# A decoder megakernel's last stage and stage borders, rearranged: expert keys from unscaled tokens, base rows stored early with an adding transfer, owners in one load, one meeting per border

## The chip, the cores and the metric

One core of one Trainium2 chip. Times are device microseconds (us) of a whole execution; the profile's span runs from the first to the last instruction of one profiled execution. Lower is better.

## What is computed

Two decoder layers on x of shape (2, 512, 128), with a context of shape (2, 77, 128). Each layer is attention, cross-attention and a feed-forward block, each on a layer norm of x and added back to x. The part that changes most is the last block, a mixture of eight experts of which each token takes one, cut from the reference:

```python
def _L1_ffn_ref(hidden_states, gate_w, sh_gate, sh_up, sh_down, rt_gate, rt_up, rt_down):
    def _swiglu(x, wg, wu, wd):
        return jax.nn.silu(x @ wg) * (x @ wu) @ wd
    x = hidden_states.reshape(-1, h)              # 1024 tokens of 128
    logits = x @ gate_w                           # 8 experts
    top_val = jnp.max(logits, axis=-1, keepdims=True)
    top_id = jnp.argmax(logits, axis=-1)
    xs = x * jax.nn.sigmoid(top_val)
    g = jnp.einsum('th,ehi->eti', xs, rt_gate)    # inner width 256
    u = jnp.einsum('th,ehi->eti', xs, rt_up)
    y = jnp.einsum('eti,eih->eth', jax.nn.silu(g) * u, rt_down)
    routed = jnp.einsum('eth,te->th', y, jax.nn.one_hot(top_id, 8))
    return _swiglu(x, sh_gate, sh_up, sh_down) + routed
x = x + _L1_ffn_ref(_layernorm(x, axis=-1), ...)
```

## The kernel before

Six stages run one after the other, each a `Block` with a program for each engine: a recurrence, cross-attention 0, a feed-forward net with ternary weights, a delta rule (linear attention), cross-attention 1 and the experts. The residual x stays in SBUF as `s.x`, [128 features, 2 batches, 512 tokens], so a layer norm takes its mean by a matmul with `mean_weights` (L76), centres on VectorE (L83), squares on ScalarE (L89), sums the squares by matmuls (L97), takes the root (L104) and the inverse (L111), spreads the inverses over partitions by matmuls (L118) and multiplies (L129).

**Stage borders.** A block ends with a meeting of all engines. After the first three stages `end_stage` (L54) adds to it: GpSimd clears the semaphores of the stage, and all engines meet a second time. The TensorE program of most stages ends in `keep_warm` (L66): matmuls of a bf16 identity whose result nobody reads. Cross-attention 0 ends with the last two projections (L957, the last of them waits for GpSimd's division L611) and 6 of these; the ternary stage ends with 10, behind the last down projection (L1376).

**Delta rule.** ScalarE and VectorE build keys (j = 1), queries (j = 0) and values (j = 2): three taps each for keys and queries (L1662), tanh (L1559, L1561), the product (L1671), squares (L1563, L1565), then `root_beta` (L1567), and for keys, then queries: TensorE sums squares per head (L1854), ScalarE takes the root (L1571), VectorE the inverse (L1677), ScalarE widens it (L1574), TensorE spreads it over rows (L1867).

**Cross-attention 1.** On SyncE's DMA queue, 3 MB of expert weights and a blank table of 1080 KB that is stored to the scratch `sorted_rows` (L2025).

**Experts.** Four loads on SyncE's queue, the first `gate_w` (L2196). A whole layer norm, then on TensorE the logits from `xn` (L2386), the tokens turned to rows (L2391), shared unit 0 (L2400), the count of tokens ahead of each token per expert (L2418, L2421), shared units 1 to 3, and `base`: residual plus shared net for each batch (L2409, L2411), left in PSUM banks 4 and 5. Then TensorE reads 15 owners, the expert of each sorted slot of 128 tokens, by 15 `value_load`s (L2430). VectorE finds the expert of each token, scales the token rows by the score (L2314), works out slots (L2321 to L2332) and owners (L2334 to L2340), and does two products for each shared unit. GpSimd scatters the 8 tiles of token rows to `sorted_rows` by indirect DMA (L2235); SyncE waits for all of them and loads 15 slots in 4 groups (L2204). For each slot n: the transpose of its rows (L2440, by groups of 4), `gate_up` (L2448), tanh (L2267), two products on VectorE (L2356, L2358), `turn_inner` (L2467), a copy (L2274), `down` (L2457), a copy to `slot_out` (L2363) and an indirect scatter to the scratch `token_out` (L2240). TensorE's order is gate_up(n), a group's transposes, down(n - 2), turn_inner(n - 1). All downs write one bank: down(n) waits until slot n - 1 has been copied out:

```python
                def down(n):
                    pe.wait_ge(sem("inner_t_ready"), n + 1)
                    if n >= 1:
                        pe.wait_ge(sem("slot_out_ready"), n)
                    for j in range(I):
                        ins = mm(bank[:, 3, 0:P], inner_t[:, n % 2, j * P:(j + 1) * P],
```

When all scatters have landed, SyncE loads `token_out` back (L2208), VectorE adds the base (L2373), and SyncE stores the output (L2212).

## Time and profile before

| | us |
|---|---|
| median of 3 runs | 675.79 (670.03 to 678.5) |
| the profiled execution | 674.54 |
| its span | 672.8 |
| recurrence, up to | 40.7 |
| cross-attention 0 | 41.9 to 346.6 |
| ternary net | 347.9 to 402.2 |
| delta rule | 403.6 to 571.1 |
| cross-attention 1 | 571.3 to 588.6 |
| experts | 588.9 to 672.8 |

TensorE is busy for 588.7 us of the span (88%), VectorE 422.0, GpSimd 306.2, ScalarE 276.9. The share says little about a single stage: what each part of it is worth is read from the timeline there, from what an engine waited for and from when the next one started. In a timeline row the bracket is the engine's idle time before the row and what ended it; "PEq" there is TensorE's own sequencer, as at a meeting of the engines. The profiled execution is 1.7 us longer than its span.

### The profile page before, as it was taken

Reading aid. Unit: us, or ns where it says so; the run is one execution under the profiler, and the core shown is the slowest. Engines: PE = TensorE matmul, PEld = TensorE weight load, DVE = VectorE, ACT = ScalarE, POOL = GpSimd, SP = SyncE. Lnnn points to the kernel's source line nnn. Section 1 sums busy time; section 2 is a strip of 40 time slices with the busy share of each in tenths; the row PEclk is TensorE's granted clock in tenths of the full one; section 3 lists DMA queues with packets and bytes.
Section 4 is the critical chain, followed back from the end, with each engine's and each line's share of the span. In section 5 each row is a group of like instructions: output and inputs, shape, how many; then the busy total and the mean of one; then the engine's idle time right before and its main releaser. Section 6 shows DMA issues by size and latency. Waiting matters only on the chain. (4 is left out here: it accounts for less than half of the span.)

```text
span 672.8 us, 9237 instructions
## 1 busy us (share of the span) xinstructions
PE 588.7 (88%) x3358; PEld 325.7 (48%) x3358; DVE 422.0 (63%) x824; ACT 276.9 (41%) x473; POOL 306.2 (46%) x277
## 2 busy tenths in 40 slices
PE   5867989999998999999969759988999988987592
PEld 3644534444434344444326325565677666565251
DVE  6953655777655457777249873679999954435152
ACT  4112455455553355555323705664444311531241
POOL 5400208888882078888800004002999930014052
PEclk8897899999999999999969988889999997978696
DMA  8100000000000000000000000000000000801212
GB/s 208 24 1 1 1 0 1 1 1 1 1 0 1 0 1 2 1 1 1 1 0 1 0 0 1 0 1 0 1 0 2 0 2 3 253 25 42 61 37 86
DMA packets 18226, 12.85 MB, mean 19 GB/s; under 512 B 4555, under 2 KB 16789, under 8 KB 18181
## 3 DMA queue, kind: packets, MB, share of 16 engines
q1 hardware_dynamic: 15829, 9.99, 5.4%
q0 software_dynamic: 1120, 1.74, 0.8%
q10 hardware_dynamic: 1232, 0.53, 0.3%
q8 instruction: 27, 0.44, 0.3%
q14 instruction: 18, 0.15, 0.1%
HBM read 9.05 MB, written 3.20 MB: 18 GB/s over the span
## 5 line engine op out<-in xcount | busy, mean ns | idle before, releaser
L752 DVE TENSOR_REDUCE peaks<-bank 128x2 f32<-128x1024 f32 (+1 forms) x80 | 91.3, 1141 | 62.2 <-PE bank L883 49.7
L669 ACT ACTIVATE probs<-bank 128x1024 f32<-128x1024 f32 (+1 forms) x80 | 78.4, 1022 | 59.0 <-PE bank L923 48.8
L941 PE MATMUL bank<-probs,values 128*64 128x512 f32 (+1 forms) x320 | 78.8, 607 | 0.0
L598 POOL TENSOR_TENSOR prob_sums<-prob_sums,probs 128x1024 f32<-128x1024 f32 x32 | 75.7, 2365 | 6.5 <-ACT probs L669 5.0
L1509 POOL TENSOR_TENSOR dr_asked<-dr_state,queries 128x512 f32<-128x512 f32 x32 | 48.9, 1529 | 54.2 <-ACT dr_state L1615 53.9
L772 DVE RECIPROCAL sum_inverse<-squared 128x256 f32<-128x256 f32 x32 | 55.0, 1735 | 21.5 <-ACT squared L681 21.5
L595 POOL TENSOR_TENSOR prob_sums<-probs 128x1024 f32<-128x1024 f32 x16 | 38.0, 2378 | 58.9 <-ACT probs L669 58.9
L1615 ACT ACTIVATE dr_state<-bank 128x256 f32<-128x256 f32 x64 | 24.5, 383 | 47.7 <-DVE dr_padded L1732 39.7
L1898 PE MATMUL bank<-dr_xn,identity 128*128 128x256 f32 x128 | 41.3, 404 | 0.8 <-DVE dr_xn L1745 0.6
L1895 PE MATMUL bank<-dr_state,identity 128*128 128x256 f32 x128 | 39.0, 386 | 1.9 <-DVE queries L1715 1.0
L603 POOL TENSOR_TENSOR prob_sums<-prob_sums,probs 77x1024 f32<-77x1024 f32 x16 | 37.9, 2367 | 0.3
L941 PEld LDWEIGHTS bank<-probs,values 128*64 128x64 f32 (+1 forms) x320 | 18.9, 136 | 32.9 <-issue 32.3
L913 PE MATMUL bank<-queries_high,keys_high 64*128 64x512 f32 (+1 forms) x160 | 34.3, 426 | 0.2
L883 PE MATMUL bank<-keys_high,queries_high 64*128 64x512 f32 x128 | 31.7, 493 | 2.0 <-DVE peaks L752 2.0
L69 PE MATMUL bank<-identity 128*128 128x512 bf16 x107 | 32.4, 436 | 0.0
L913 PE MATMUL bank<-queries_high,keys_low 64*128 64x512 f32 (+1 forms) x160 | 31.5, 390 | 0.0
L913 PE MATMUL bank<-queries_low,keys_high 64*128 64x512 f32 (+1 forms) x160 | 31.5, 390 | 0.0
L118 PE MATMUL bank<-identity,deviation 128*128 128x128 f32 (+1 forms) x132 | 24.7, 363 | 6.8 <-DVE deviation L111 6.7
L1739 DVE TENSOR_REDUCE bank<-dr_padded 128x32 f32<-128x288 f32 x64 | 29.1, 455 | 1.1
L2240 POOL DMA_INDIRECT token_out<-slot_out,slot_rows x15 | 14.4, 958 | 31.1 <-DVE slot_out L2363 26.5
L1898 PEld LDWEIGHTS bank<-dr_xn,identity 128*128 128x128 f32 x128 | 20.2, 188 | 16.1 <-DVE dr_xn L1745 13.0
L1745 DVE TENSOR_TENSOR dr_xn<-bank,keys 128x256 f32<-128x256 f32 x64 | 26.8, 419 | 1.1
(436 smaller groups left out, 1175.4 us busy)
## 6 DMA issues: line engine op xcount, KB each, us to landing
sorted_rows<-blank_rows SPq DMA_DIRECT2D x1, 1080.0 KB, 13.5
x_wkv<-in_L_xattn_Wkv SPq DMA_DIRECT2D x2, 512.0 KB, 6.5
rt_in<-in_L_ffn_rt_gate SPq DMA_DIRECT2D x1, 1024.0 KB, 6.1
rt_in<-in_L_ffn_rt_up SPq DMA_DIRECT2D x1, 1024.0 KB, 8.6
slot_rows<-sorted_rows SPq DMA_DIRECT2D x3, 288.0 KB, 3.9
x_rows<-in_x ACTq DMA_DIRECT2D x1, 512.0 KB, 4.1
x_wq<-in_L_xattn_Wq SPq DMA_DIRECT2D x1, 512.0 KB, 4.0
x_wo<-in_L_xattn_Wo SPq DMA_DIRECT2D x1, 512.0 KB, 9.0
```

What stands on the lines that cost most here:

```text
L69: s.nc.tensor.matmul(s.bank[:, slot, :], s.identity16[:, :], s.identity16[:, :].rearrange("p (o n) -> p o n", o=1).to_broadcast([P, SEQ // ...
L595: s.pool(nc.gpsimd.tensor_tensor(total, probs[:, side, 0, :, :], probs[:, side, 1, :, :], ALU.add))
L598: s.pool(nc.gpsimd.tensor_tensor(total, total, probs[:, side, kt, :, :], ALU.add))
L603: nc.gpsimd.tensor_tensor(prob_sums[0:w, side, :, :], prob_sums[0:w, side, :, :], probs[0:w, side, KT - 1, :, :], ALU.add).then_inc(sem("p ...
L669: a(probs[0:w, n % 2, kt, :, :], bank[0:w, at:at + 2, :], ACT.Exp).then_inc(sem("probs_ready"), 1)
L752: v.tensor_reduce(target, source, AX.X, ALU.max).then_inc(sem("max_taken"), 1)
L772: v.reciprocal(inverse[:, n % 2, at], sum_rows[:, at]).then_inc(sem("sums_inverted"), 1)
L913: mm(bank[0:w, at0 + hh, :], rows[at, j, tile], columns[at, j, :], start=rows is keys_high and columns is queries_high, stop=False)
L941: ins = mm(bank[at, OUT, :], values[0:w, kt, j * P + hh * DH0:j * P + (hh + 1) * DH0], probs[0:w, n % 2, kt, hh, :], start=kt == 0, stop=k ...
L1509: g.tensor_tensor(asked[:, token % 2, :, :, :], S[:, (token + 1) % STEPS, :, :, :], queries8[:, :, :, token:token + 1].rearrange("p d i o ...
L1895: mm(out, s.identity[:, :], S[:, token % STEPS, halves[b], :, :].rearrange("p i k d -> p (i k d)"), start=True, stop=False)
L1898: mm(out, s.identity[:, :], update[:, halves[b], :, :].rearrange("p i k d -> p (i k d)"), start=False, stop=True).then_inc(sem(f"state_adv ...
```

## The change

It has six parts.

1. Borders: `end_stage` only remembers the semaphores. GpSimd clears them at the end of the next stage's program (`clear_finished`), and the second meeting goes. GpSimd's programs are written after the others for that; what it executes is otherwise the same.
2. `keep_warm`: at the end of cross-attention 0, 12 ahead of the last projection and 3 behind it in place of 6 behind; in the ternary net 5 ahead of the last down projection and 4 behind in place of 10 behind.
3. Delta rule: keys first on ScalarE and VectorE. The keys' tanh goes ahead of beta's, the keys' product and square ahead of the queries' last two taps, the keys' root ahead of `root_beta`. Four single `keep_warm` matmuls are added: one within each of the two sums (L1854) and one within each of the two spreads of rows (L1867).
4. Cross-attention 1: a second store of blank rows, 960 KB, to the part of `token_out` that takes empty rows; GpSimd waits for it before its first scatter.
5. Experts, front: VectorE centres first; logits and token rows come from `centered` (unscaled), so the choice of expert needs no inverse. Inverses, score and rows follow; ScalarE scales the rows, 8 activations of 128x128, with a factor of score times inverse. The batches go in the order (1, 0). The owners are read by one `load` of 15 registers, ahead of the second `base`. `base` is copied to SBUF and stored to the output at once; 8 `keep_warm` follow the last `base`.
6. Experts, slots and end: groups of 3, 4, 4, 4 slots; downs go round banks 3, 4, 5, so down(n) waits for the copy of slot n - 3. At the end GpSimd waits for the scatters and issues one transfer that adds `token_out` to the output in DRAM.

```diff
     def end_stage(self):
...
-        self.nc.clear_and_free_semaphores([self.semaphores.pop(name) for name in own])
-        self.nc.all_engine_barrier()
+        assert not self.finished
+        self.finished = [self.semaphores.pop(name) for name in own]
+
+    def clear_finished(self):
+
+        self.nc.clear_and_free_semaphores(self.finished)
+        self.finished = []
...
-                project_out(BATCH - 1, range(PAIRS - 2, PAIRS))
-                keep_warm(s, 6, 0)
-
+                project_out(BATCH - 1, range(PAIRS - 2, PAIRS - 1))
+                keep_warm(s, 12, 0)
+                project_out(BATCH - 1, range(PAIRS - 1, PAIRS))
+                keep_warm(s, 3, 0)
...
+                        if b == 1 and j == J - 1:
+                            keep_warm(s, 5, 2)
                         pe.wait_ge(sem("q2_ready"), J * b + j + 1)
...
-                keep_warm(s, 10, 2)
+                keep_warm(s, 4, 2)
...
+                half_tanh(0, 1)
+                for b in range(BATCH):
+                    act.wait_ge(sem("dr_projected"), 6 + b + 1)
+                    a(root_beta[:, b, :], bank[:, 6 + b, :], ACT.Tanh, scale=0.5).then_inc(sem("beta_tanh"), 1)
+                square(0, 1)
+                half_tanh(1, 0)
...
+                square(1, 0)
+                root_lengths(0)
+                act.wait_ge(sem("beta_tanh"), 2)
+                a(root_beta[:, :, :], root_beta[:, :, :], ACT.Sqrt, scale=0.5, bias=half[:, :]
+                  ).then_inc(sem("beta_ready"), 1)
+                widen_lengths(0)
+                root_lengths(1)
+                widen_lengths(1)
...
+                sp.dma_start(s.token_out[TOK:, :].rearrange("(n p) d -> p n d", p=P), s.blank[:, :, 0:P]
+                             ).then_inc(sem("empty_stored"), 16)
...
-                sp.wait_ge(sem("routed_scattered"), 16 * SLOTS)
-                for b in range(BATCH):
-                    sp.dma_start(returned[:, 4 * b:4 * b + 4, :], s.token_out[b * SEQ:(b + 1) * SEQ, :].rearrange(
-                        "(n p) d -> p n d", p=P)).then_inc(sem(f"returned_{b}"), 16)
...
+                for n, b in enumerate(BATCHES):
+                    sp.wait_ge(sem("base_rows_ready"), n + 1)
+                    sp.dma_start(out[b].rearrange("(n p) d -> p n d", p=P), base_rows[:, 4 * b:4 * b + 4, :]
+                                 ).then_inc(sem("base_stored"), 16)
+                sp.wait_ge(sem("stored"), 16)
...
+                pool.wait_ge(sem("base_stored"), 16 * BATCH)
+                pool.wait_ge(sem("routed_scattered"), 16 * SLOTS)
+                g.dma_start(out.rearrange("b (p n) d -> (b p) (n d)", p=P // BATCH),
+                            s.token_out[0:TOK, :].rearrange("(p n) d -> p (n d)", p=P), accum_op=ALU.add, max_dma_last_dim=4096
+                            ).then_inc(sem("stored"), 16)
...
+                for t in range(TILES):
+                    act.wait_ge(sem("tokens_turned"), t // 4 + 1)
+                    a(token_rows[:, t, 0:P], bank[:, 4 + t // 4, (t % 4) * P:(t % 4 + 1) * P], ACT.Copy,
+                      scale=factor[:, t, :]).then_inc(sem("token_rows_ready"), 1)
...
+                for n, b in enumerate(BATCHES):
+                    norm_mean(s, pe, k0 + n, s.x[:, b, :])
+                keep_warm(s, 2, 7)
                 pe.wait_ge(sem("moe_gate_loaded"), 16)
-                for b in range(BATCH):
-                    pe.wait_ge(sem("xn_ready"), xn0 + b + 1)
+                for m, b in enumerate(BATCHES):
+                    pe.wait_ge(sem("ln_centered"), k0 + m - s.uncentered + 1)
...
+                for b in range(BATCH):
+                    norm_variance(s, pe, k0 + b, SEQ)
...
+                def load_owners():
+                    kept = [pe.alloc_register(f"owner_{n}") for n in range(SLOTS)]
+                    pe.wait_ge(sem("owners_ready"), 1)
+                    pe.load(kept, owner_index[0:1, 0:SLOTS])
+                    return [pe.snap(register, min_val=0, max_val=EXPERTS - 1) for register in kept]
...
+                for n in range(I + 1):
                     shared_unit(n)
-                base(0)
-                base(1).then_inc(sem("base_ready"), 1)
-                pe.wait_ge(sem("owners_ready"), 1)
-                owners = [pe.value_load(owner_index[0:1, n:n + 1], min_val=0, max_val=EXPERTS - 1)
-                          for n in range(SLOTS)]
+                pe.wait_ge(sem("shared_ready"), I)
+                base(BATCHES[0])
+                shared_unit(I + 1)
+                owners = load_owners()
+                pe.wait_ge(sem("shared_ready"), 2 * I)
+                base(BATCHES[1])
+                keep_warm(s, 8, 7)
...
-                    if n >= 1:
-                        pe.wait_ge(sem("slot_out_ready"), n)
+                    if n == 1:
+                        pe.wait_ge(sem("base_rows_ready"), BATCH)
+                    if n >= 3:
+                        pe.wait_ge(sem("slot_out_ready"), n - 2)
                     for j in range(I):
-                        ins = mm(bank[:, 3, 0:P], inner_t[:, n % 2, j * P:(j + 1) * P],
+                        ins = mm(result(n), inner_t[:, n % 2, j * P:(j + 1) * P],
```

## Rows read from the trace of the kernel before

**Rows 1.** Page, part 2: granted TensorE clock in 40 slices of the span, in tenths.

```profile
PEclk8897899999999999999969988889999997978696
```

**Rows 2.** Timeline 40 to 46: start, duration (us), engine, line, operation, count, idle before.

```profile
40.00 0.69 DVE L449 COPY residual<-bank 128x512 f32<-128x512 f32 x1 [1.90 <-PE bank L495]
...
41.94 0.15 POOL L580 MEMSET x_ones<- 128x64 f32 x1 [15.24 <-POOLq L60]
```

**Rows 3.** Timeline 333 to 356: cross-attention's end and the ternary stage's start.

```profile
342.00 2.07 PE L957 MATMUL bank<-values,x_wo 128*128 128x512 f32 x2 [4.38 <-POOL values L611]
...
344.12 0.69 DVE L776 TENSOR_TENSOR residual<-residual,bank 128x512 f32<-128x512 f32 x1 [3.51 <-PE bank L957]
...
347.92 3.54 PE L76 MATMUL bank<-residual,mean_weights 128*128 128x512 f32 x4 [1.28 <-PEq L60]
```

**Rows 4.** Timeline 392 to 440: the ternary stage's end and the delta rule's start.

```profile
398.30 3.88 PE L69 MATMUL bank<-identity 128*128 128x512 bf16 x10
...
399.22 0.69 DVE L1268 TENSOR_TENSOR residual<-residual,token_unscale 128x512 f32<-128x512 f32 x1
...
403.60 0.63 PE L1826 MATMUL bank<-identity,dr_w_rows 128*128 128x128 f32 x4 [1.42 <-PEq L60]
...
404.32 1.98 PE L76 MATMUL bank<-residual,mean_weights 128*128 128x512 f32 x4
```

**Rows 5.** Timeline 561 to 583: a stage border with one meeting alone.

```profile
571.37 0.52 PE L2090 MATMUL bank<-identity,x_w_rows 128*128 128x128 f32 x3 [0.30 <-PEq L1467]
```

**Rows 6.** Timeline 429 to 440 again: the delta rule's lengths.

```profile
432.50 1.15 ACT L1567 ACTIVATE root_beta<-root_beta,dr_half 128x1024 f32<-128x1024 f32 x1
432.54 2.97 PE L1854 MATMUL bank<-head_sum,dr_tanh 128*128 128x16 f32 x16
433.56 0.26 ACT L1571 ACTIVATE lengths<-bank 128x128 f32<-128x128 f32 x1
```

**Rows 7.** Tile gate_w: its load (ns), first and last start, time to landing.

```profile
L2196 SPq DMA_DIRECT2D gate_w<-in_L_ffn_gate_w x1: 341/341/341, 588.9 to 588.9; - x1
...
DMA to landing us min/median/max: 3.7/3.7/3.7
```

**Rows 8.** Timeline 583 to 634: the experts stage up to the first sorted slot.

```profile
593.11 3.28 PE L97 MATMUL bank<-mean_weights,squared 128*128 128x1 f32 x16 [1.78 <-ACT squared L89]
...
606.01 0.17 DVE L2321 TENSOR_SCALAR filled_tiles<-bank 128x8 f32<-128x8 f32 x1 [0.68 <-PE bank L2421]
...
608.74 1.14 POOL L2235 DMA_INDIRECT sorted_rows<-token_rows,token_slot_index  x1 [17.56 <-DVE token_rows L2314]
...
610.90 2.07 PE L2400 MATMUL bank<-moe_xn,sh_gate 128*128 128x512 f32 x2 [3.11 <-DVE shared_inner L2348]
...
629.45 1.09 PE L2440 MATMUL bank<-identity,slot_rows 128*128 128x128 f32 x4 [8.00 <-issue]
```

**Rows 9.** Chain of work that ended last: start, duration (us), what.

```profile
617.77 2.89 DMA sorted_rows<-token_rows,token_slot_index
...
620.68 3.14 DMA slot_rows<-sorted_rows
623.82 5.62 issue
...
640.58 0.22 PE bank L2467 x2
640.79 0.86 PE bank L2448 x2
...
642.09 0.45 PE bank L2457 x4
...
656.24 0.71 PE bank L2457 x4
...
663.22 2.22 DMA token_out<-slot_out,slot_rows
```

**Rows 10.** DMA issues: engine, count, KB each, median us to landing.

```profile
sorted_rows<-blank_rows SPq DMA_DIRECT2D x1, 1080.0 KB, 13.5
...
b_first<-in_L_attn_B_re POOLq DMA_DIRECT2D x2, 16.0 KB, 3.8
```

430 lines of the change are left out of this document (221 added, 209 removed).

## The prediction

> **What bounds the kernel now.** I read the clock row of the page first [rows 1]: TensorE is mostly granted its high level (2.4 GHz), with stretches at the low one (1.2 GHz, half) in slice 21 (0.6), slices 24 to 27 (0.8) and the last seven (0.6 to 0.9). Then the timeline at each place that the diff touches, reading starts and the bracket: who was idle, for how long, and who ended it. Last the chain of waits, which covers the experts stage only.
>
> At the first border VectorE's last row ends at 40.69 and the next stage starts at 41.94: 1.25 us [rows 2]. At the second, the last projection waited 4.38 us for GpSimd and ran at the low level (342.00 to 343.9); VectorE is done at 344.81, but the stage ends with TensorE's warming matmuls, 1.28 us before 347.92, that is at 346.64 [rows 3]. At the third, VectorE is done at 399.91, and ten warming matmuls hold the stage until 402.18, 1.42 us before 403.60 [rows 4]. A border with one meeting alone costs 0.30 us [rows 5]. So two of the three borders are set by work that nobody reads.
>
> In the delta rule the keys' root (433.56) starts only when root_beta has ended (433.65 by its row), while TensorE has just begun the queries' sums [rows 6].
>
> The experts stage is a serial chain: gate weights, norm, choice, slots, eight scatters, one load, then 15 slots, then the way out. Gate weights land 3.7 us after their issue, at 592.6 [rows 7]. The first scatter starts at 608.74, and TensorE, ready at 621.45, starts the first sorted slot at 629.45 after 8.00 us that the profile calls issue: these are the 15 owner reads, 0.53 us each [rows 8]. The chain shows how much counts: sorted rows have landed at 623.82, and 5.62 us of issue follow [rows 9].
>
> **The change, step by step.**
>
> *Borders.* A border of 1.25, 1.28 and 1.42 us becomes one of 0.30 [rows 2 to 5]: 0.95 + 0.98 + 1.12 = 3.05 us. The clears move to GpSimd's queue behind its last work. In cross-attention 0 that is the division which the last projection waits for, so a clear (at most the 0.95 removed) runs beside 1.7 us or more of projection, addition and warming; in the other two stages GpSimd is done early. Without that cover it would give back 0.95 once.
>
> *Warming at the ends.* Second border: the 12 matmuls start at 337.62 when TensorE has nothing to do. One takes 0.215 us at the high level, an estimate: half of some 0.43 at the low one, where ten took 3.88 with the clock rising at their end [rows 4]. So 12 take 2.6 us and end at 340.2, leaving 1.8 us of the 4.38. At the high level the last projection takes some 1.05 in place of 1.9, so VectorE ends near 343.9 and three warmings near 343.8: 346.64 becomes 343.9, 2.7 us. If the clock falls all the same, TensorE ends near 345.3: 1.3 us. I take 2.7. The next stage then starts warm or nearly so: its four mean matmuls took 3.54 us, and 1.98 in a stage that started high [rows 3, 4]. VectorE has other work first; I count half of the 1.56: 0.8. Third border: 10 behind become 4 behind, which end at 398.46 + 4 x 0.43 = 400.2 at worst, beside VectorE's 399.91: 2.1 us. The 5 put ahead need at most 2.15 us in a gap of 2.1. Together 5.6, bounds 3.4 and 6.6.
>
> *Delta rule, keys first.* The root no longer waits for root_beta (1.15) and its table load is moved with it, so the keys' inverse and widening come 1.2 to 1.4 earlier. TensorE must have done the queries' sums (2.97, partly at the low level) before it can use them [rows 6]: if that binds, nothing is gained; if the four added warmings keep it at the high level, some 1.5 more. I take 1.4, bounds 0 and 2.9.
>
> *Second blank store.* 960 KB behind the 1080 KB that took 13.5 us to land [rows 10]. At this stage's rate, 4.1 MB (3 MB of weights and the first store) landed in 15 us, some 280 GB/s, so it lands about 3.5 us behind the first store's 587.5, near 591; with another full 13.5 it would be 601. It is needed at 602. SyncE's loads queue behind it: gate_w could come some 0.5 later. Zero, at worst 2 us. What is late next in the new order is gate_w itself: the centred tokens are ready by 591.7, the weights at 592.6 [rows 7].
>
> *Experts, front.* New chain from 592.8: 16 logit passes, half of them at the low level like the variance passes (0.2 us each; the same idle time precedes them), 2.4; choice 1.3 beside 16 variance passes 3.28, to 598.5; count 0.6, to 599.1. In the old order count to first scatter took 606.01 to 608.74, 2.73 [rows 8]; score, factor and the first ScalarE row (0.26 for 128x128 from PSUM [rows 6]) add 0.9: first scatter 602.8, 5.9 earlier. Eight scatters have a pitch of (617.77 - 608.74)/7 = 1.29, more than a ScalarE row, so GpSimd stays the pace. Landing 2.89 and load 3.14 follow [rows 9]: sorted rows at 617.8 in place of 623.82.
>
> TensorE has to get there too: behind the count 8 turning and 16 spreading passes, to 603.0. Old count end to old base end was 15.5 us with 3.1 to 3.9 idle [rows 8]; 12.0 of work in the new order, then 8 warmings 1.7, the load 0.5 to 1, and 1.0 of waits for the shared products: 618.6. Against 629.45 that is 10.9 us. Both ways arrive within 1 us of each other, so neither hides much.
>
> *One load.* Its price no row shows: from one read's share, 0.53, to all fifteen, 8.0. It is one instruction, so I take 0.8. At 8.0 it would stand ahead of the second base and cost 7.2. The Trainium skill (DMA: Bandwidth & Descriptors, Latency and other measured facts) gives a floor of about 0.6 us for such a load; by that the sum keeps its value, and no run here shows yet whether the floor is paid once or for each register.
>
> *Slots.* From first transposes to the last scatter's start it took 663.22 - 629.45 = 33.8 us [rows 8, 9]. The first part ran at the low level (1.09 for four transposes): warm, some 1.6 + 0.5 less. Inside, turn 0.22, gate_up 0.86 and down 0.45 make 1.53 a slot, while eight slots took 656.24 - 642.09 = 14.15, or 1.73 each without the one group of transposes among them (0.33); the difference is down waiting for VectorE's copy of the slot before. With three banks that wait is gone; GpSimd needs 1.29 a scatter and stays below. 13 x 0.20 = 2.6. Sum 4.7, bounds 2.5 and 5.5.
>
> *The way out.* Old: scatter landed 665.44 [rows 9], end 672.8, 7.4 us for load, add, store. New: one adding transfer of 512 KB on GpSimd's queue. The nearest rows: a scatter of 64 KB lands 2.2 after its start, a small direct one on that queue 3.8 [rows 9, 10]. To it come a lead of 0.75 as before each scatter, and the bytes: 1.7 us at some 300 GB/s once, 5.1 if reads of both sides and the write add. Bounds 4.7 and 9.6; I take 7.4, in the middle: zero. The Trainium skill (DMA: Bandwidth & Descriptors, Anatomy of one DMA, SWDGE path) fits 2.0 us plus bytes over 436 GB/s for such queues, for plain copies; by it the way out would take 4 us and the whole change 3.4 us more. The base stores go out at 614 to 619 beside the group loads; they hide behind the slots.
>
> Sum: 3.05 + 5.6 + 1.4 + 10.9 + 4.7 + 0 = 25.65. The span becomes 647.1, the execution 648.9 (1.7 more, as before). The profiled execution (674.54) is 1.25 below the median of 675.79, so I say 650.
>
> **Rivals.**
> - *The load pays for each register.* For: 0.53 each today. Against: one instruction. 650 + 7.2 = 657.
> - *The adding transfer takes its packets in turn.* 4 KB rows over 16 engines are 8 each; if each waits for the one before at a scatter's 2.2 us: 17.6 + 0.75 against 7.4, 661. For: an addition must read before it writes. Against: packets of a scatter clearly overlap.
> - *The clock takes back the warm parts.* The front and the slots stay partly low: +4 to +6, 655.
> - *Little of it counts.* Another wait ends where each removed one did. For: sorted rows and TensorE arrive together. Against: a chain of 5.62 of issue, and TensorE idle for 8.00 [rows 8, 9]. Some 665.
> - *Slower.* The adding transfer is spread over one DMA engine, not 16: 512 KB at a sixteenth of 300 GB/s is 28 us once, 84 for two reads and a write: 727. It decides from a transfer of about 46 us on. Against: 128 rows divide by 16.
>
> **How the numbers follow.** Forecast 0.62, load 0.08, packets in turn 0.10, clock 0.12, little 0.05, slower 0.03. The good bounds of the terms add up to 8 (1.0 + 1.5 + 0.8 + 2.7, and 2 for the front), so the range begins at 642; it ends at 661, with the packets in turn. It holds the first four. About 2% is what a measurement can tell from no change: below 662.3 is faster. The first four give 0.92 for faster; "little" is the 0.05 for the same, the last rival the 0.03 for slower.
>
> **What would show it.** Borders: 0.3 us between the last row and the next stage's first, three times; second stage end set by VectorE. The owner reads: an idle time of TensorE of about 1 us near the last shared unit, not 8. First scatter 14 us into the experts stage (19.9 before). Downs at a pitch of 1.53 to 1.6 with no release by the copy. The end: 7.4 us from the last scatter's landing. The prediction is wrong if slots start later than 31 us into the stage, if the pitch stays at 1.8, or if the adding transfer takes over 12 us.

## The result, and the profile after

| us | forecast | measured |
|---|---|---|
| the changed kernel | 650, range 642 to 661 | 637.49 median of 4 (636.34 to 644.16) |
| the kernel before | | 674.22 median of 4 (670.03 to 678.5) |
| ratio | | 0.948, interval [0.938, 0.957] |

Faster, as forecast, but by 36.7 us where the sum gave 25.65, and below the range. The interval is wide, because the time of this kernel differs from execution to execution. Two more groups of 6 executions of the unaltered changed kernel (below) gave 644.9 and 643.0. All 16 together have a median of 643.8 (636.28 to 646.31), inside the forecast's range, and 50 executions of the kernel before, run beside the kernels of this study, have 675.3: 31.5 us. So of the 11 us that the first result is beyond the forecast, some 6 are the kernel and 5 a fortunate first group. The ratios below leave out executions that lie more than 1.5% above the fastest of their kernel (two of the third group among them), so a ratio and a difference of medians need not agree; each ratio is to the kernel before in the same group (medians 674.0 to 675.9).

What goes with the time of an execution is the mean granted clock of TensorE. The first row is the granted clock in the profile of the first group (636.34 us), the second the same row for the third group (641.4 us). The row of before is [rows 1].

```profile
PEclk8798899999999999999999998999999998899997
```

```profile
PEclk8898899999999999999998999999899998897996
```

Read next a table by stretches: for each, the length, busy time of each engine, and the mean granted clock in the column PEclk (1.00 is the high level throughout). Before:

```profile
44.00:74.00 30.00, 24.73 (x97) 15.97 (x97) 11.05 (x20) 7.21 (x14) 3.01 (x3) 0.77 0.00 1
336.00:356.00 20.00, 14.19 (x52) 6.74 (x49) 9.68 (x17) 5.42 (x12) 1.56 (x4) 0.74 0.00 0
396.00:416.00 20.00, 15.84 (x65) 9.26 (x66) 6.96 (x14) 5.54 (x13) 8.22 (x17) 0.83 0.00 1
430.00:450.00 20.00, 17.83 (x90) 15.23 (x91) 12.35 (x17) 12.66 (x16) 0.00 (x0) 0.75 0.00 1
548.00:566.00 18.00, 13.33 (x475) 10.62 (x474) 8.17 (x42) 4.27 (x9) 0.00 (x0) 0.72 0.02 4
```

These are the start of cross-attention 0, the second border, the third border, the lengths of the delta rule and its last part. After, third group, the same places, then the experts' front:

```profile
44.00:74.00 30.00, 24.93 (x100) 15.36 (x100) 12.51 (x22) 7.98 (x14) 4.10 (x4) 0.83 0.00 1
334.00:352.00 18.00, 15.49 (x81) 9.84 (x80) 12.17 (x23) 5.19 (x12) 1.56 (x4) 0.91 0.00 0
386.00:406.00 20.00, 16.18 (x78) 8.72 (x77) 10.21 (x20) 7.56 (x16) 8.24 (x17) 1.00 0.00 1
412.00:432.00 20.00, 18.36 (x106) 12.98 (x105) 16.12 (x19) 13.85 (x18) 0.00 (x0) 1.00 0.00 1
530.00:548.00 18.00, 14.63 (x487) 11.52 (x486) 7.62 (x43) 3.32 (x6) 0.00 (x0) 0.72 0.01 3
573.00:602.00 29.00, 26.95 (x147) 19.98 (x146) 14.55 (x40) 9.12 (x19) 9.65 (x17) 0.88 0.25 73
```

After, first group: cross-attention 0's start and the experts' front, both higher.

```profile
44.00:74.00 30.00, 25.21 (x106) 16.03 (x106) 13.79 (x23) 8.96 (x17) 4.10 (x4) 0.89 0.00 1
571.00:597.00 26.00, 23.79 (x146) 16.77 (x146) 14.28 (x39) 9.01 (x19) 9.64 (x17) 1.00 0.24 67
```

By the mean clock of the profiles (0.931, 0.958, 0.970) and the two levels, before spends some 93 us of its span at the low one, the third group's profile 54, the first group's 38. Where the low level lies at a border or in the lengths of the delta rule, the change has taken it away (0.74 to 0.91 in the third group's profile and 1.00 in the first's, 0.83 to 1.00 and 0.91, 0.75 to 1.00 in both); at the start of cross-attention 0, in the last part of the delta rule and in the experts' front it comes and goes.

Now the borders, in the timeline of the first group's profile: starts, durations, idle time in brackets.

```profile
39.55 0.69 DVE L454 COPY residual<-bank 128x512 f32<-128x512 f32 x1 [1.90 <-PE bank L500]
...
40.57 0.33 PE L770 MATMUL bank<-identity,ctx_rows 77*128 77x77 f32 x2 [1.05 <-PEq L253]
...
337.83 1.13 PE L904 MATMUL bank<-values,x_wo 128*128 128x512 f32 x2 [1.79 <-POOL values L1008]
338.80 0.81 PE L74 MATMUL bank<-identity 128*128 128x512 bf16 x3
339.00 0.69 DVE L723 TENSOR_TENSOR residual<-residual,bank 128x512 f32<-128x512 f32 x1 [2.56 <-PE bank L904]
340.23 1.96 PE L81 MATMUL bank<-residual,mean_weights 128*128 128x512 f32 x4 [0.62 <-PEq L582]
...
389.02 1.03 PE L74 MATMUL bank<-identity 128*128 128x512 bf16 x4
...
389.95 0.69 DVE L1269 TENSOR_TENSOR residual<-residual,token_unscale 128x512 f32<-128x512 f32 x1
391.17 0.99 PE L1800 MATMUL bank<-identity,dr_w_rows 128*128 128x128 f32 x4 [1.12 <-PEq L1105]
```

At the first border VectorE ends at 40.24 and TensorE starts the next stage 0.33 later (1.29 before, where its first row is at 41.98). The last projection (L904 here, L957 before) waits 1.79 us in place of 4.38, as the 12 warmings fill the rest, runs at the high level (1.13 for 2.07), and both engines are done together at 339.6 to 339.7. From there to the next stage it is 0.54 us, and from 390.64 to 391.17 at the third border 0.53. The idle time of 1.12 there is not the border but TensorE being done 0.6 ahead of VectorE. Against the kernel before [rows 3, 4] the two stretches are 3.52 and 3.16 us shorter (5.92 to 2.40 and 5.53 to 2.37, from the start of the last projection or last down to the next stage's first matmul; the last down of before starts at 398.07).

The experts' front, timeline of the first group's profile:

```profile
571.06 0.35 SPq L2245 DMA_DIRECT2D gate_w<-in_L_ffn_gate_w  x1
...
573.64 1.95 PE L2448 MATMUL bank<-gate_w,centered 128*128 128x8 f32 x16
575.45 1.93 PE L102 MATMUL bank<-mean_weights,squared 128*128 128x1 f32 x16
578.01 0.17 DVE L2368 TENSOR_SCALAR filled_tiles<-bank 128x8 f32<-128x8 f32 x1
...
592.12 0.49 PE L2492 MATMUL bank<-identity,residual 128*128 128x128 f32 x2 [1.27 <-DVE shared_inner L2401]
...
593.65 2.01 SPq L2253 DMA_DIRECT2D slot_rows<-sorted_rows  x4
...
594.90 1.89 PE L74 MATMUL bank<-identity 128*128 128x512 bf16 x8
596.62 0.49 PE L2514 MATMUL bank<-identity,slot_rows 128*128 128x128 f32 x3
```

The same in the third group's, where the front is partly low:

```profile
576.28 1.95 PE L2448 MATMUL bank<-gate_w,centered 128*128 128x8 f32 x16 [0.47 <-DMA gate_w<-in_L_ffn_gate_w]
...
578.09 3.25 PE L102 MATMUL bank<-mean_weights,squared 128*128 128x1 f32 x16
...
585.55 1.14 POOL L2280 DMA_INDIRECT sorted_rows<-token_rows,token_slot_index  x1 [9.87 <-ACT token_rows L2301]
```

The owners are read inside the 1.27 us of idle time at 592.12, which the profile puts down to VectorE's product, not to the load: the 8.00 of issue in [rows 8] is gone. The count is there 6.9 us into the stage (578.01; 17.1 before). The first scatter starts 10.5 us into the stage in the first group's profile and 12.2 in the third's (19.8 before); the first sorted transposes follow at 25.6 and 28.3 (40.6 before). In the first, the load of the sorted rows is issued at 593.65 and lands 2.8 later (216 KB), and the eight warmings end at 596.8: rows and TensorE still arrive together.

The chain of waits through the slots and the way out (start, duration, what), first group:

```profile
606.63 0.45 PE bank L2533 x4
...
608.15 0.45 PE bank L2533 x4
...
625.10 2.24 DMA token_out<-slot_out,slot_rows
```

Starts of the downs (L2533) are 1.52 us apart, against 1.73 before [rows 9], and no copy of VectorE stands between them. The DMA issues, with median us to landing, show the adding transfer and the base stores ahead of it:

```profile
out<-base_rows SPq DMA_DIRECT2D x2, 256.0 KB, 5.5
out<-token_out POOLq DMA_DIRECT2D x1, 512.0 KB, 5.2
```

### The profile page after: what moved, and what is told of

It reads as the page before. It is cut to its first block and busy times, and to the rows that moved or that the text cites. A ratio compares the mean times of both kernels' runs of the same rounds, so it can differ in the third digit from the quotient of the medians.

```text
span 634.4 us, 9169 instructions
## 1 busy us (share of the span) xinstructions
PE 570.3 (90%) x3372; PEld 315.0 (50%) x3372; DVE 420.6 (66%) x824; ACT 279.4 (44%) x481; POOL 307.1 (48%) x278
## 3 DMA queue, kind: packets, MB, share of 16 engines
q1 hardware_dynamic: 16709, 10.45, 6.1%
## 5 line engine op out<-in xcount | busy, mean ns | idle before, releaser
L860 PE MATMUL bank<-queries_high,keys_low 64*128 64x512 f32 (+1 forms) x160 | 31.5, 391 | 0.0
L123 PE MATMUL bank<-identity,deviation 128*128 128x128 f32 (+1 forms) x132 | 21.4, 327 | 6.8 <-DVE deviation L116 6.7
L1872 PEld LDWEIGHTS bank<-dr_state,identity 128*128 128x128 f32 x128 | 22.8, 189 | 8.9 <-ACT dr_state L1580 3.7
```

What stands on the lines that cost most here:

```text
L860: mm(bank[0:w, at0 + hh, :], rows[at, j, tile], columns[at, j, :], start=rows is keys_high and columns is queries_high, stop=False)
L1872: mm(out, s.identity[:, :], S[:, token % STEPS, halves[b], :, :].rearrange("p i k d -> p (i k d)"), start=True, stop=False)
```

## The experiments

**The three parts alone.** Each is the kernel before with one part of the change: `p_borders` has parts 1 and 2 of the change's list, `p_delta` part 3, `p_experts` parts 4 to 6. The diffs are those parts of the diff above, for example for the delta rule

```diff
+                half_tanh(0, 1)
                 for b in range(BATCH):
                     act.wait_ge(sem("dr_projected"), 6 + b + 1)
-                half_tanh(0, 1)
...
+                        if tile % 4 == 3 and tile < TILES - 1:
+                            keep_warm(s, 1, 0)
```

> The kernel before with parts 1 and 2 alone: one meeting per border, the clears at the end of GpSimd's next program, warming matmuls moved ahead. By the forecast 3.05 + 5.6 = 8.65 us less. By the trace of the changed kernel 0.96 + 3.52 + 1.58 + 3.16 = 9.2 us less between the same instructions. A theory that the 2.76 us by which cross-attention 0 was shorter in front of its last projection came from these parts says about 12; a theory that it is drawn anew from one execution to the next says 9.2, with that stretch (300.1 us before, 297.3 after) anywhere between in this profile.

> The kernel before with part 3 alone: keys first in the delta rule, with the four warming matmuls. By the forecast 1.4 us less (0 to 2.9). By the trace of the changed kernel the stage became 5.4 us shorter (167.8 to 162.4), so 5.4 less if this part did it; if some of that came from the clock that the new border left behind, 1.4 to 3 here and the rest only with part 2.

> The kernel before with parts 4, 5 and 6 alone: the blank store and the whole new experts stage behind the old borders. By the forecast 15.6 us less. By the trace of the changed kernel 15.1 us up to the first sorted slot, 5.2 in the slots and 0.3 behind them: 20.6 less. If the front was fast only because the earlier stages left the clock high, it will show variance sums of 3.3 us in place of 1.8 and about 16 less.

Measured, against 675.9 us for the kernel before (17 executions): borders 664.60, ratio 0.985 [0.981, 0.988]; delta rule 670.84, 0.993 [0.991, 0.996]; experts 656.66, 0.972 [0.967, 0.976]. By the ratios that is 10.3, 4.7 and 19.2 us, 34.2 together: the parts add up to the whole within the spread of executions. Each is larger than its terms of the forecast (8.65, 1.4 and 15.6); the delta rule's and the experts' intervals (2.9 to 6.4 and 16.3 to 22.1 us) lie above them, the borders' (8.0 to 12.6) does not, and it holds both values of its expectation. In the profile of the experts' part alone the first sorted transposes come 27.4 us into the stage, and the slots take 28.49, as in the whole; its variance sums take 2.71 us, between the two values of its expectation. In the profile of the delta rule alone TensorE sums keys, warms, sums on, and the root of the lengths (L1507) goes before that of beta (L1527):

```profile
430.98 0.96 PE L1818 MATMUL bank<-head_sum,dr_tanh 128*128 128x16 f32 x8
...
433.06 0.28 ACT L1507 ACTIVATE lengths<-bank 128x128 f32<-128x128 f32 x1
433.23 1.14 ACT L1527 ACTIVATE root_beta<-root_beta,dr_half 128x1024 f32<-128x1024 f32 x1
...
435.72 1.16 PE L1834 MATMUL bank<-identity,wide_lengths 128*128 128x128 f32 x8
```

From the first projection to the first spread of rows (L1834 here) it is 20.46 us where it was 22.49, and from there to the first product behind the spreads (L1859 in the changed kernel) 4.67 where it was 5.70: 3.06 us, more than the upper bound of 2.9. The whole stage is 3.5 us shorter in this profile (164.2 for 167.8), not the 5.4 of the first expectation; its first 10.49 us, up to the projections, are as before.

**One load or fifteen.** The changed kernel with the old reads:

```diff
-                    kept = [pe.alloc_register(f"owner_{n}") for n in range(SLOTS)]
                     pe.wait_ge(sem("owners_ready"), 1)
-                    pe.load(kept, owner_index[0:1, 0:SLOTS])
+                    return [pe.value_load(owner_index[0:1, n:n + 1], min_val=0, max_val=EXPERTS - 1)
+                            for n in range(SLOTS)]
```

> The changed kernel with the 15 separate reads of owners in place of the one load, at the load's place ahead of the second base. If one load costs what one read did and each read still costs 0.53, TensorE is later by 7.4 us there, less what it waited anyway for the shared product (1.3): 6 to 7 us slower than the changed kernel. If the reads would now hide, as the sorted rows land at about the same time as TensorE is ready, less than 1 us.

650.24 us, ratio 0.960 [0.955, 0.965], 6.4 more than the 643.8 of the changed kernel, as expected. TensorE's timeline in its profile:

```profile
605.92 0.77 PE L2491 MATMUL bank<-identity,residual 128*128 128x128 f32 x2 [7.22 <-issue]
...
611.17 2.33 PE L74 MATMUL bank<-identity 128*128 128x512 bf16 x8
```

The idle time is 7.22 us in place of 1.27, and what stands behind it runs low: four rows of base take 5.3 us in place of 2.7. Stage start to the first sorted transposes is 36.9 us against 28.3 in the third group's profile, where the variance sums were low too: 8.6 in all. So the one load adds at most the 1.27 us, and the step from fifteen reads to one is worth 6 us of waiting and some 2.6 of clock behind it in this profile.

**One bank for the downs.**

```diff
-                    if n >= 3:
-                        pe.wait_ge(sem("slot_out_ready"), n - 2)
+                    if n >= 1:
+                        pe.wait_ge(sem("slot_out_ready"), n)
...
-            return bank[:, 3 + n % 3, 0:P]
+            return bank[:, 3, 0:P]
```

> The changed kernel with all downs in bank 3 again, each waiting for the copy of the slot before. By the forecast's step 13 x 0.20 = 2.6 us slower; the stretch from the first sorted transposes to the last scatter's start goes from 28.5 to 31 us. If the banks were not what held the pitch at 1.73, no difference.

645.49 us, ratio 0.956 [0.952, 0.960]. First transposes to last scatter 30.96 us against 28.48: 2.5, where the term was 2.6. The wait is back in TensorE's timeline:

```profile
607.23 0.71 PE L2533 MATMUL bank<-rt_down,routed_inner_t 128*128 x4 [0.26 <-DVE slot_out L2429]
```

**The second meeting.** The changed kernel with `all_engine_barrier()` back in `end_stage`; the clears stay at the next stage's end.

```diff
         self.finished = [self.semaphores.pop(name) for name in own]
+        self.nc.all_engine_barrier()
```

> The changed kernel with the second meeting of all engines back at the three borders; the clears stay at the end of GpSimd's next program. If a border is worth its own length, 1 us each or less (the clears are gone from it): up to 2.9 us slower than the changed kernel. If the shorter borders also spared TensorE the low clock at the start of cross-attention 0 and of the delta rule, 2.8 us and more on top, 5 to 7 us, and the trace shows low stretches near 46 to 54 us again.

648.17 us, ratio 0.962 [0.958, 0.965]: 4 us over the changed kernel's 643.8, between the two expectations. At the third border:

```profile
393.33 0.63 PE L1801 MATMUL bank<-identity,dr_w_rows 128*128 128x128 f32 x4 [1.45 <-PEq L61]
```

1.45 in place of 1.12, and 0.33 more at the other two borders too: 1.0 us for the three. Where the other 3 lie is not shown. The profile is the fastest of its group (644.80 us), no longer than the second group's profile of the changed kernel (spans 642.6 and 643.0). It has one stretch that is much longer, the delta rule's last part (133.6 us from the first spread product to the next stage, 126.8 to 128.3 in the changed kernel), at a low level for 20 us there, and makes up for it elsewhere. Of the 0.95 to 1.12 by which each border of before exceeds one of 0.30, a second meeting is thus 0.33; by difference the rest went with the clears.

**The warming matmuls, one group at a time.** The changed kernel without the eight ahead of the slots (`u_no_warm8`), without the four of the delta rule (`u_delta_no_warm`), with cross-attention 0's end as before (`u_old_x0_warm`), and without the two ahead of the logits (`u_front_cold`):

```diff
-                keep_warm(s, 8, 7)
...
-                        if tile % 4 == 3 and tile < TILES - 1:
-                            keep_warm(s, 1, 0)
...
-                        keep_warm(s, b, 0)
...
-                project_out(BATCH - 1, range(PAIRS - 2, PAIRS - 1))
-                keep_warm(s, 12, 0)
-                project_out(BATCH - 1, range(PAIRS - 1, PAIRS))
-                keep_warm(s, 3, 0)
+                project_out(BATCH - 1, range(PAIRS - 2, PAIRS))
+                keep_warm(s, 6, 0)
...
-                keep_warm(s, 2, 7)
```

> The changed kernel without the 8 warming matmuls behind the last base. The sorted rows land at about the time at which these end (593.65 + 2.8 = 596.45 against 596.6), so as mere work they cost 0.2 us: 0 to 0.2 us faster. If they keep the clock up for the first slots, up to 3 us slower, with the first gate_up matmuls at the low level.

> The changed kernel without the four single warming matmuls in the delta rule. The order alone gave 1.66 us in the trace (first spread of rows 19.4 us behind the projections in place of 21.0), the clock the rest up to the first spread matmul (3.07 in all). If these four matmuls hold the clock, the queries' sums take 3 us again and it is 1.4 to 2 us slower; if they only cost their own time, 0.4 to 0.9 faster.

> The changed kernel, with cross-attention 0 ending as before: six warming matmuls behind the last projection, none ahead of it. By the step of the prediction: last projection to the next stage's start 5.3 in place of 2.4 us (2.7 to 3.5 more), and the next stage's four mean matmuls at the low level again, 3.5 in place of 2.0 us, of which half or more is on the path: 641 to 643 in all against 637. Rival (the ternary stage's clock does not hang on its start): only the 2.7.

> The changed kernel without the two warming matmuls ahead of the logits in the experts stage: TensorE then waits some 2 us for centred tokens and gate weights with nothing in between. Theory (the front came out 4 us shorter than forecast in part because the clock stayed high through logits and variance sums): the 16 logit passes and the 16 variance passes take 3.2 us each where they took 1.95, the first scatter starts 1.5 to 2.5 us later in the stage (10.5 in the changed kernel), the time 638 to 640. Rival (two matmuls of 0.4 us cannot hold the clock; what held it is the stage before): logits 1.95 as before and no change, 637.

Measured: 638.1, 642.3, 644.8 and 642.0 us, ratios 0.944 [0.941, 0.947], 0.952 [0.947, 0.956], 0.955 [0.951, 0.959] and 0.951 [0.947, 0.955]. None is slower than the changed kernel beyond the noise (0.948 to 0.953 in its three groups). The first is even near the first group's time: its executions drew mean clocks of 0.955 to 0.970. In single profiles the first three groups do show an effect in their place. Without the eight, the first slots are low (3.24 for the matmuls that took 1.98), and the slots take 30.12 us for 28.48:

```profile
603.50 3.24 PE L2521 MATMUL bank<-rt_in,slot_x 128*128 x4 [0.67 <-ACT slot_x L2312]
```

Without the four, the queries' sums are partly low (2.48), the spread of the keys' rows is low (3.62 for sixteen passes, 1.95 for the queries' sixteen), and the two stretches of the delta rule are 0.94 and 1.55 us longer:

```profile
427.78 3.62 PE L1841 MATMUL bank<-identity,wide_lengths 128*128 128x128 f32 x16
...
432.30 1.95 PE L1841 MATMUL bank<-identity,wide_lengths 128*128 128x128 f32 x16
```

With the old end of cross-attention 0, the border stretch is 4.41 us for 2.40: the projection is low (1.80 for 1.13) and six warmings stand behind it, but the next stage's mean matmuls stay high (1.96):

```profile
339.25 1.80 PE L904 MATMUL bank<-values,x_wo 128*128 128x512 f32 x2 [4.38 <-POOL values L1006]
...
343.66 1.96 PE L81 MATMUL bank<-residual,mean_weights 128*128 128x512 f32 x4 [0.30 <-PEq L582]
```

So of the 3.5 us by which the second border is shorter, 2.0 come from moving the warmings (2.7 to 3.5 were expected), and the warm start of the ternary stage is not owed to them: these four matmuls take 1.95 or 1.96 us in all 15 profiles with the new borders, and 3.54 to 3.56 in the three with the old ones. The theory of the fourth expectation fell: the logits took 1.95 us after the wait too, and only the variance sums behind them 3.18, as in the unaltered third group (3.25).

**Three groups of warmings at once, and the changed kernel again.** `u_no_added_warm` makes the first three of these edits together; `after_again` and `after_third` are the changed kernel unaltered.

> The changed kernel once more, unaltered, to have more times of it beside the others of this group. Theory (most of what came beyond the forecast is time at the high clock level, and that part differs from execution to execution): 637 us as the median, single times from 635 to 645, and they follow the mean granted clock: 0.970 goes with 636 to 638, 0.955 with 643 to 645, about 5 us for each 0.01. The time between the landmarks of cross-attention 0 (first to last projection, 297.3 us in the first profile) moves with it. Rival (the stages are shorter in themselves): times within 1 us of one another, at any mean clock.

> The changed kernel a third time, unaltered. Theory (its time follows the mean granted clock of the execution, which is drawn anew each time): about 641 as the median, single times from 636 at a clock of 0.970 to 646 at 0.948, both kinds present. Rival (a group of executions keeps to one level): all within 2 us of 637 or all within 2 us of 645.

> The changed kernel without three of its groups of warming matmuls at once: cross-attention 0 ends as before (6 behind the last projection, none ahead), the four single ones of the delta rule and the 8 ahead of the sorted slots are gone. By the stretches that each of these set in the profiles so far (2.0 at the border, 0.9 and 1.5 in the delta rule, 1.6 in the first slots) the sum is 6 us: 648 to 650 against 641 to 645 of the changed kernel. Rival (what warming gives in one place the clock takes back in another): the time of the changed kernel within 2 us, with the same share of the span at the low level.

Without the three: 646.99 us, ratio 0.959 [0.955, 0.963], against 642.99, 0.949 [0.944, 0.955], for the changed kernel in the same group: 4 us by the medians and 6.6 by the ratios, where 6 were expected and 2 or less by the rival. The two intervals barely clear each other. But its profile does not show the 6 where they were added up: beside the 2.0 at the border, the two stretches of the delta rule are 0.1 and 0.8 us longer (20.56 and 5.43), not 0.9 and 1.5, and the slots take 28.48, not 1.6 more; the delta rule's last part takes 131.7 for 128.2.

```profile
427.19 3.24 PE L1839 MATMUL bank<-identity,wide_lengths 128*128 128x128 f32 x16
```

So a group of warmings is worth something together, but what each gives in its place differs from profile to profile. The changed kernel again: 644.87, ratio 0.953 [0.950, 0.956], 8 us over the 637 that were expected of it; that the times follow the clock was right. Its 16 executions put in order of the mean granted clock are nearly in order of time: 636.3 to 637.9 us at 0.967 to 0.970, 639.7 to 641.4 at 0.965 to 0.958, 642.3 to 646.3 at 0.956 to 0.948. A line through them falls 4.0 us for each 0.01 of clock, one through those of before (0.920 to 0.939, 680.5 to 669.9 us) 3.7. The second group lies wholly at 0.948 to 0.956, the third runs over the whole range.

**The way out.** The changed kernel with the old one; VectorE adds the base rows from SBUF, not from PSUM.

```diff
-                    sp.wait_ge(sem("base_rows_ready"), n + 1)
-                    sp.dma_start(out[b].rearrange("(n p) d -> p n d", p=P), base_rows[:, 4 * b:4 * b + 4, :]
...
+                sp.wait_ge(sem("routed_scattered"), 16 * SLOTS)
+                for b in range(BATCH):
+                    sp.dma_start(returned[:, 4 * b:4 * b + 4, :], s.token_out[b * SEQ:(b + 1) * SEQ, :].rearrange(
...
-                g.dma_start(out.rearrange("b (p n) d -> (b p) (n d)", p=P // BATCH),
```

> The changed kernel with the old way out: no early store of the base rows, no adding transfer; SyncE loads the token rows back when all scatters have landed, VectorE adds the base rows (from SBUF, where it read PSUM before), SyncE stores the output. Theory (both ways take the same): last scatter's start to the end 9.3 to 9.6 us against 9.2 to 9.3 with the adding transfer, time within 1 us of the changed kernel. Rival (the early base stores cost something by lying beside the group loads, or the load path is shorter now that GpSimd's queue is done): 1 to 3 us faster than the changed kernel.

640.47 us, ratio 0.951 [0.946, 0.956], not to be told from the changed kernel (0.949 in the same group). Last scatter's start to the end: 9.43 us against 9.29 in both profiles above. The chain of waits shows what took the place of one transfer:

```profile
627.37 2.21 DMA token_out<-slot_out,slot_rows
...
630.00 3.34 DMA returned<-token_out
```

**Holding the clock up.** Can the stretches that are still low be won? `v_warm` puts warming matmuls into the waits of cross-attention 0's norms and into the delta rule's last part, `v_x0_warm` into the norms alone:

```diff
                 for b in range(BATCH):
                     norm_mean(s, pe, k0 + b, s.x[:, b, :])
+                keep_warm(s, 2, OUT)
...
+                keep_warm(s, 3, OUT)
                 pe.wait_ge(sem("x0_h"), 2)
...
                             norm_mean(s, pe, k0 + 4, s.ctx_t[:, :])
+                            keep_warm(s, 3, 1)
                             norm_variance(s, pe, k0 + 4, BATCH * CTX, CTX)
+                            keep_warm(s, 9, 1)
```

> The changed kernel with warming matmuls put into TensorE's remaining waits ahead of stretches at the low level: cross-attention 0's three norms (2 behind the first means, 3 behind the first rows, 2 behind the second means, 3 and 9 in the norm of the context), and in the delta rule's last part one of 256 columns behind each group of small matmuls. In the changed kernel's profile the level is low at 52 to 57, 62 to 67 and 534 to 545 us, some 20 us in all. Theory: these stretches go high; what ran in them takes half as long where TensorE set the pace: 3 to 6 us less in cross-attention 0, 1 to 2 in the delta rule, 631 to 634 in all. Rival (the clock falls there for another reason than the waits in those places): the stretches stay or come up elsewhere, and the added matmuls cost up to 2 us: 637 to 640.

> The changed kernel with warming matmuls in the waits of cross-attention 0's norms alone (2 behind the first means, 3 behind the first rows, 2 behind the second means, 3 and 9 in the context's norm). In the run before, with a part in the delta rule beside it, cross-attention 0 took 295.7 us from first to last projection where the changed kernel took 297.3 and 302.5, and the delta rule took 135.0 where it had taken 126.8 and 128.3. Theory (the part in the delta rule did the harm): cross-attention 0 295 to 297, delta rule 127 to 129, time 2 to 5 us under the changed kernel of this group. Rival (the low stretch in the delta rule grows because the earlier one is gone): delta rule 132 to 135 again and no gain in all.

644.9 us, ratio 0.954 [0.950, 0.957], and 642.98, 0.953 [0.950, 0.956], each as the changed kernel in its group (644.87 and 642.99): no gain in either. The table by stretches of `v_x0_warm`:

```profile
44.00:74.00 30.00, 28.12 (x135) 16.97 (x134) 15.00 (x26) 10.76 (x19) 4.10 (x4) 1.00 0.00 1
528.00:556.00 28.00, 22.91 (x517) 17.89 (x516) 10.81 (x48) 5.09 (x10) 0.00 (x0) 0.63 0.01 3
```

Cross-attention 0 stays at the high level (1.00 for 0.83) and takes 294.7 us from start to last projection, 4.1 less than the 298.8 of the third group. The delta rule's last part is low for 20 us in place of 10 and takes 132.3 us, 4.1 more than 128.2. In this profile the one lost what the other gained. The part in the delta rule was not at fault: `v_warm` with it shows the same (295.7 and 135.0). The rival's numbers came out (132 to 135, no gain), but its cause is not shown: `u_meetings`, `u_old_x0_warm` and `u_no_added_warm` have the long stretch too (133.6, 131.7, 131.7) with nothing added in cross-attention 0, which takes 298.6 to 298.9 us from first matmul to last projection there, as in the third group, while `p_borders` has a short cross-attention 0 (296.4) and a short last part (126.3). Why the low stretch in the delta rule is long in these five profiles and short in the other nine of kernels with the changed delta rule and borders is open.

## Why the forecast was too small

The profile of the third group (span 639.5) is nearest to the middle of the 16 executions; the first group's (634.4) is of the result itself. Landmark by landmark against before (672.8), with the forecast's terms:

| stretch | change, us, third group | first group | forecast |
|---|---|---|---|
| start to cross-attention 0 | -1.6 | -1.4 | -0.95 |
| cross-attention 0, first matmul to last projection | -1.2 | -2.8 | 0 |
| second border with its warming | -3.5 | -3.5 | -3.7 |
| ternary stage | -0.4 | -1.6 | -0.8 |
| third border with its warming | -3.2 | -3.2 | -3.2 |
| delta rule | -5.6 | -5.4 | -1.4 |
| cross-attention 1 | 0 | 0 | 0 |
| experts up to the first sorted transposes | -12.2 | -15.0 | -10.9 |
| slots | -5.3 | -5.3 | -4.7 |
| way out | -0.3 | -0.3 | 0 |
| sum | -33.3 | -38.4 | -25.65 |

The mechanism of each part held; what failed is sizes. Two terms were too small, the delta rule's and the start of the experts' front, and one was put at nothing: what the clock of an execution gives in stretches that no edit touches, cross-attention 0 above all.

*Borders and warming at the ends: right.* The first border itself is 0.96 us shorter (1.29 to 0.33), all three together 7.6 against 7.85; the other 0.7 of the first row lies ahead of the border, in the recurrence, which no edit touches. The two engines are done together at the second as worked out (339.6 and 339.7; "VectorE ends near 343.9 and three warmings near 343.8"). The ternary stage, which now starts warm, was 0.4 us shorter in this profile and 1.6 in the first group's, around the 0.8 taken, and that did not come from moving the warmings. Counted from the end of the last engine's work, a border takes 0.33 at the first and 0.53 to 0.54 at the other two; the 0.30 of [rows 5] is TensorE's idle time there.

*Delta rule: the mis-sized term, 4.2 of the 7.7 us (4.0 of 12.8 in the first group's profile).* I wrote that an earlier root is worth 1.4 at most unless the added warmings hold TensorE at the high level, "some 1.5 more", and took the lower value in the middle of 0 and 2.9. The row [rows 6] already had the answer: the sums took 2.97 us "partly at the low level" in a place whose wait the change fills, and 12 of the 13 profiles with the new order and its four warmings show 20.45 to 20.47 and 4.66 to 4.67 us for the two stretches, where before has 22.49 and 5.70: both gains, 3.06 us. The two profiles with the new order and without the four show 2.2 and 0.6 us of it. Taking the middle of "either or" where the change contains the condition for the better case was the fault. The remaining 2.6 are the stage's start up to the projections (10.49 to 8.85), high where it was partly low, though not in the first group's profile (10.45), and all that follows the spreads (129.09 to 128.17), neither of which I had priced. The part alone measured 4.7.

*Experts' front: 10.9 taken, 12.2 to 15.0 measured.* The step that failed is the start of the new chain, "16 logit passes, half of them at the low level", behind weights that land 3.7 us after their issue. The 3.7 was one profile's: with the experts stage as before, they landed 1.6 and 1.7 us after it in `p_borders` and `p_delta`, here the former:

```profile
L2207 SPq DMA_DIRECT2D gate_w<-in_L_ffn_gate_w x1: 341/341/341, 576.2 to 576.2; - x1
...
DMA to landing us min/median/max: 1.6/1.6/1.6
```

In the first and the third group's profile they landed 2.5 and 2.9 us after it, and the passes ran at the high level in every profile of a kernel with this front (1.85 to 1.95, not 2.4): together some 1.5 us. The variance sums were the 3.28 of the forecast in the third group (3.25), but high (1.93) in the first, which is about half of what brings 12.2 to 15.0. The remaining steps held: from VectorE's first row on the count to the first scatter 3.6 us (3.6 expected), rows and TensorE arriving together, the load below 1.3 us.

*Slots: right,* 5.3 against 4.7, the bank round 2.5 against 2.6, the pitch 1.52 against 1.53. *The way out: right,* zero between 4.7 and 9.6, though by compensation: the adding transfer lands 5.2 us after its issue. By the Trainium skill's page DMA: Bandwidth & Descriptors (Anatomy of one DMA, SWDGE path) the estimate is 2.0 us plus 512 KB over 436 GB/s, 3.2 us; the trace does not agree for this adding transfer, its row shows 5.2. The floor of about 0.6 us for a register load, in the Trainium skill's page DMA: Bandwidth & Descriptors (Latency and other measured facts), is not paid for each register: the idle time around the one load is 1.27 us in all. Fifteen single reads took 7.22 us, 0.48 each, which is below that floor.

*The rivals.* The load paying for each register, packets in turn and the slow single engine have fallen (1.27 us of idle time; 5.2 us to landing), and so has "little of it counts". "The clock takes back the warm parts" holds in part: the front is low in the third group and still shorter than forecast. What I lacked was its opposite: the clock *gives*. My reading of the clock row passed over its first five slices (0.7 to 0.9), the recurrence and the start of cross-attention 0, and my sum held warm parts only next to the edits, while the mean clock of the whole rose from 0.92 to 0.94 before to 0.95 to 0.97. At 3.7 us for each 0.01 that rise (from 0.928 to 0.957 in the means) is worth some 10 of the 31.5 us, an estimate from the line through before's executions; part of it was in my terms. What makes one execution draw more of the high level than another, no run here shows.

*The range.* It began at 642 because I added up the good bounds of separate terms. The 16 executions run from 636.3 to 646.3 by themselves, so a spread of 5 us to each side belonged on top.

## What to carry to other kernels

When a change removes waits of the bottleneck engine, price the clock as a term of its own: list the low stretches of the profile before, mark those whose wait the change fills, and count them at the high level with what they hold; but do not add up gains of single warmings: three groups taken out at once did not show in one profile the sum of what each had shown, and where one stage was held high (two kernels), a later one was low for longer, for a reason that stays open. Before a landing time of one profile goes into a sum, look for it in a second profile: here it was 3.7 us in one and 1.6 in another. Where the time of one kernel spreads by 1.5% with its mean clock, take a second group of executions before explaining the last 5 us. Where the condition for the better of two cases is itself part of the change, take that case, not the middle.

## What the runs showed of the hardware that was not expected

Fifteen scalar reads on TensorE cost more than their 7.2 us of idle time: the four rows of matmuls behind them ran at the low level, 5.3 us in place of 2.7, and the way to the first slot was 8.6 us longer in all. Where warming held cross-attention 0 at the high level (granted clock 0.83 to 1.00 in that stretch), the stage was 4.1 us shorter, and the delta rule's last part, some 480 us later, 4.1 us longer; that the one causes the other is not shown. A second meeting of all engines is 0.33 us; by difference, most of what else a border lost went with the clears of a stage's semaphores. An adding transfer of 512 KB from DRAM to DRAM on GpSimd's queue lands in 5.2 us, beside 2.2 for a scatter of 64 KB on the same queue, and the whole way out is equal to load, add and store (9.3 and 9.4 us from the last scatter).
